# First tile's LayerNorm and last tile's final down pass, by 128-token chunks

### What is the reference?

```python
xn = layernorm(x)
q, k = l2norm(heads(xn @ Wq.T)), l2norm(heads(xn @ Wk.T))
v = heads(xn @ Wv.T)
attn = softmax(q @ k.T - slope_h * |pos_k - pos_q|, where 0 <= pos_k - pos_q < 128)
s = concat(attn @ v) @ Wo.T
h = silu(xn @ (w_gate / 127).T) * (xn @ (w_up / 127).T)
y = h @ (w_down / 127).T
out = x + s * silu(y)
```

### What does the change do?

At the start, the x of tile 0 comes in four DMAs of 128 tokens with a semaphore each in place of one DMA, and VectorE and ScalarE do statistics, root and scaling chunk by chunk; the weight casts wait for the second of the four chunks. At the end, the second down pass of the last tile has the chunks as the outer loop and all 24 k-steps inside, with a semaphore count for each chunk, on which the epilogue waits. For that its six weight slices are all in SBUF at once: four in the usual slots, and the last two (j = 10 and 11) in the XN buffer that no tile uses any more, which are now loaded ahead of slices 4 to 9.

```diff
--- before.py
+++ after.py
@@ -181,6 +181,12 @@
 
         XT_BANK = (4, 6, 5, 7)
 
+        def last_slot(j):
+
+            if j < 4:
+                return wd_slot(6 + j)
+            return XN[(LAST + 1) % 2][:, 2048 * (j - 4):2048 * (j - 4) + 2048]
+
         def first_wa(kind, eh):
 
             if kind == "k":
@@ -198,15 +204,18 @@
         wa_cast = {(nm, eh): mk(f"{nm}{eh}_cast") for nm in ATTN_W for eh in range(2)}
         gu_cast = [mk(f"gu_cast{i}") for i in range(8)]
         wd_cast = [mk(f"wd_cast{i}") for i in range(4)]
+        wl_ld = [mk(f"wl_ld{i}") for i in range(2)]
         wa_st = {(nm, eh): mk(f"{nm}{eh}_st") for nm in ATTN_W for eh in range(2)}
         gu_st = [mk(f"gu_st{i}") for i in range(8)]
         wd_st = [mk(f"wd_st{i}") for i in range(4)]
         x1_ld, xe0_ld = mk("x1_ld"), mk("xe0_ld")
+        x00_ld = [mk(f"x00_ld{i}") for i in range(4)]
         out_st = mk("out_st")
 
         xt_done, pj_done, kt_done = mk("xt_done"), mk("pj_done"), mk("kt_done")
         qk_done, av_done, at_done = mk("qk_done"), mk("av_done"), mk("at_done")
         wo_done, ga_done, up_done, dn_done = mk("wo_done"), mk("ga_done"), mk("up_done"), mk("dn_done")
+        dl_done = mk("dl_done")
 
         ln_rt, xn_ev, sq_done, rt_done, kt_ev, v_ev = (mk("ln_rt"), mk("xn_ev"), mk("sq_done"),
                                                        mk("rt_done"), mk("kt_ev"), mk("v_ev"))
@@ -389,6 +398,24 @@
                     for tc in range(TCN):
                         holder[4 * dh + tc] = (yg_done, 8 * g + 4 * dh + tc + 1)
 
+            def last_down():
+
+                for tc in range(TCN):
+                    take(4 + tc)
+                    for j in range(6):
+                        if tc == 0 and j < 4:
+                            d = 12 * LAST + 6 + j
+                            t.wait_ge(wd_ld[d % 4], 16 * (d // 4 - 2))
+                        elif tc == 0:
+                            t.wait_ge(wl_ld[j - 4], 16)
+                        for k in range(4):
+                            hc = 4 * j + k
+                            i = t.matmul(bank(4 + tc),
+                                         HID[:, 512 * hc + 128 * tc:512 * hc + 128 * tc + 128],
+                                         last_slot(j)[:, 512 * k:512 * k + 512],
+                                         start=(hc == 0), stop=(hc == HCN - 1))
+                    i.then_inc(dl_done, 1)
+
             t.wait_ge(id_ld, 16)
             xn_transpose(0)
             t.wait_ge(ones_done, 2)
@@ -429,13 +456,21 @@
                 if g + 2 < NTILES:
                     xn_transpose(g + 2)
                 down(g, 0, 1, 6)
-                down(g, 1, 0, 6)
+                if g < LAST:
+                    down(g, 1, 0, 6)
+                else:
+                    last_down()
 
         def act_program(a):
             def ln_root(g):
+                if g == 0:
+                    for tc in range(TCN):
+                        a.wait_ge(mv_done, tc + 1)
+                        a.activation(st(RSTD0 + tc), st(MV0 + 2 * tc + 1), AF.Sqrt,
+                                     bias=CST[:, 0:1]).then_inc(ln_rt, 1)
+                    return
                 a.wait_ge(mv_done, 4 * g + 4)
-                if g > 0:
-                    a.wait_ge(ln_ap, 4 * g)
+                a.wait_ge(ln_ap, 4 * g)
                 a.activation(st(RSTD0, 4), STAT[:, MV0:MV0 + 8].rearrange("p (t u) -> p t u", u=2)
                              [:, :, 1], AF.Sqrt, bias=CST[:, 0:1]).then_inc(ln_rt, 1)
 
@@ -528,8 +563,12 @@
                 fill(AFTER_WO)
 
             def epilogue(g, dh):
-                a.wait_ge(dn_done, 12 * g + 6 * dh + 6)
+                last = g == LAST and dh == 1
+                if not last:
+                    a.wait_ge(dn_done, 12 * g + 6 * dh + 6)
                 for tc in range(TCN):
+                    if last:
+                        a.wait_ge(dl_done, tc + 1)
                     n = 8 * g + 4 * dh + tc
                     o = 512 * (n % 2)
                     if n > 1:
@@ -581,13 +620,12 @@
             def ln_stats(g):
                 if g == 1:
                     v.wait_ge(x1_ld, 16)
-                elif g < 3:
-                    v.wait_ge(x0_ld, 16 if g == 0 else 32)
+                elif g == 2:
+                    v.wait_ge(x0_ld, 16)
                 else:
                     v.wait_ge(x_ld, 16 * (g - 2))
-                if g > 0:
-                    v.wait_ge(mv_done, 4 * g)
-                    v.wait_ge(ln_ap, 4 * g)
+                v.wait_ge(mv_done, 4 * g)
+                v.wait_ge(ln_ap, 4 * g)
                 for i in range(8):
                     v.bn_stats(st(BN0 + 6 * i, 6),
                                (XE if g == 1 else XL)[:, 512 * i:512 * i + 512]
@@ -597,11 +635,11 @@
                     v.bn_aggr(st(MV0 + 2 * tc, 2), st(BN0 + 12 * tc, 12)).then_inc(mv_done, 1)
 
             def ln_recip(g):
-                v.wait_ge(ln_rt, g + 1)
+                v.wait_ge(ln_rt, g + 4)
                 v.reciprocal(st(RSTD0, 4), st(RSTD0, 4)).then_inc(ln_rc, 1)
 
             def ln_apply(g, tc):
-                v.wait_ge(ln_rc, g + 1)
+                v.wait_ge(ln_rc, g + 4 if g > 0 else tc + 1)
                 if g == 1:
                     v.wait_ge(xt_done, tc + 1)
                 elif g > 1:
@@ -726,11 +764,22 @@
             for i in range(2):
                 v.memset(VP[i][:, :].rearrange("p (kc h c) -> p kc h c", kc=4, c=65)
                          [:, :, :, 64:65], 1.0).then_inc(ones_done, 1)
-            for g in range(2):
-                ln_stats(g)
-                ln_recip(g)
-                for tc in range(TCN):
-                    ln_apply(g, tc)
+            for at in range(5):
+                if at < 4:
+                    v.wait_ge(x00_ld[at], 16)
+                    for i in (2 * at, 2 * at + 1):
+                        v.bn_stats(st(BN0 + 6 * i, 6), XL[:, 512 * i:512 * i + 512]
+                                   ).then_inc(bn_done, 1)
+                    v.wait_ge(bn_done, 2 * at + 2)
+                    v.bn_aggr(st(MV0 + 2 * at, 2), st(BN0 + 12 * at, 12)).then_inc(mv_done, 1)
+                if at > 0:
+                    v.wait_ge(ln_rt, at)
+                    v.reciprocal(st(RSTD0 + at - 1), st(RSTD0 + at - 1)).then_inc(ln_rc, 1)
+                    ln_apply(0, at - 1)
+            ln_stats(1)
+            ln_recip(1)
+            for tc in range(TCN):
+                ln_apply(1, tc)
             norms("k", 0)
             v.wait_ge(eb_ld, 16)
 
@@ -814,6 +863,9 @@
                         projected("q", g, 0)
                 if d < 16:
                     s.wait_ge(wd_st[d % 4], 48)
+                if g == LAST and j > 9:
+                    s.dma_start(last_slot(j - 6), wT["wd"][j]).then_inc(wl_ld[j - 10], 16)
+                    return
                 s.wait_ge(dn_done, d - 3)
                 s.dma_start(wd_slot(d), wT["wd"][j]).then_inc(wd_ld[d % 4], 16)
 
@@ -821,7 +873,9 @@
                 s.dma_start(buf[:, :].rearrange("p (tc d) -> p tc d", tc=TCN), x_rows(g)
                             ).then_inc(sem, 16)
 
-            load_x(0, XL, x0_ld)
+            for tc in range(TCN):
+                s.dma_start(XL[:, 1024 * tc:1024 * tc + 1024], x_rows(0)[:, tc]
+                            ).then_inc(x00_ld[tc], 16)
             s.dma_start(IDT[:, :], id_in).then_inc(id_ld, 16)
             load_x(1, XE, x1_ld)
             store_wa("v", 0)
@@ -880,7 +934,11 @@
                     s.wait_ge(wo_done, 8 * g + 8)
                     load_wa("v", g + 2, 1)
                 refill(4)
-                for j in range(4, 12):
+                if g == LAST:
+                    s.wait_ge(up_done, HCN * LAST)
+                    load_wd(g, 10)
+                    load_wd(g, 11)
+                for j in range(4, 10 if g == LAST else 12):
                     load_wd(g, j)
 
         def gp_program(gp):
@@ -909,7 +967,7 @@
                     gp.wait_ge(wd_st[j % 4], 16 * (j // 4))
                 gp.dma_start(wd_slot(j), w_in["wd"][j]).then_inc(wd_cast[j % 4], 16)
 
-            gp.wait_ge(x0_ld, 16)
+            gp.wait_ge(x00_ld[1], 16)
             for kind in ("v", "k"):
                 for eh in range(2):
                     cast_wa(kind, eh)
```

### Where does the old version spend its time?

How to read it: one execution, slowest core, us unless ns; L and a number is a source line. 1 busy time by engine, 2 the same in 40 slices (tenths; PEclk the granted TensorE clock), 3 DMA queues, 4 the chain that set the end, 5 groups by cost and what they waited for, 6 DMA issues and landing times.

```text
span 3255.0 us, 58202 instructions; the slowest of 8 cores (3241.4 to 3255.0 us)
## 1 busy us (share of the span) xinstructions
PE 3150.6 (97%) x19328; PEld 1524.4 (47%) x19328; DVE 1578.2 (48%) x2884; ACT 1198.2 (37%) x2111; POOL 127.3 (4%) x228
## 2 busy tenths in 40 slices
PE   6887999999999999999999999999999999999998
PEld 3333444444444444444444444444444444445453
DVE  3541645536365453644546365453644536355453
ACT  3431533424243242533425344242433425334241
POOL 1110000000000000000000000000000000000000
PEclk9898999999999999999999999999999999999999
DMA  9999655465554745546455554645546455454443
GB/s 221 213 210 251 189 159 185 136 197 176 163 173 139 230 140 175 198 139 200 139 194 179 165 175 139 223 144 181 191 128 216 139 180 186 140 177 138 157 161 94
DMA packets 193725, 564.82 MB, mean 174 GB/s; under 512 B 21152, under 2 KB 21152, under 8 KB 176544
## 3 DMA queue, kind: packets, MB, share of 16 engines
q1 hardware_dynamic: 158624, 441.55, 43.4%
q0 software_dynamic: 34816, 119.55, 13.8%
HBM read 527.47 MB, written 60.82 MB: 181 GB/s over the span
## 4 chain that ended last, share of the span: by engine, by line
PE 92%; DMA 7%; issue 0%; DVE 0%; ACT 0%; POOL 0%; DVEq 0%; POOLq 0%; ACTq 0%; SPq 0%
PE psB L288 40%; PE psA L256 19%; PE psB L383 10%; PE psA L383 9%; PE psA L359 7%; PE psA L314 2%; PE psA L333 2%; PE psA L270 2%; DMA WGU<-wg 2%; DMA HID<-wk 1%; DMA WD<-wd 1%; DMA WA<-wq 1%; PE psA L344 1%; PE psB L238 1%; DMA wgT_s<-WGU 1%
## 5 line engine op out<-in xcount | busy, mean ns | idle before, releaser
L288 PE MATMUL psB<-XN,WGU 128*128 128x512 bf16 x6144 | 1391.2, 380 | 14.8 <-DMA WGU<-wg 14.6
L288 PEld LDWEIGHTS psB<-XN,WGU 128*128 128x128 bf16 x6144 | 582.9, 98 | 687.6 <-issue 18.0
L256 PE MATMUL psA<-WA,XN 128*128 128x512 bf16 x2944 | 649.8, 382 | 26.0 <-DMA WA<-wq 15.7
L665 DVE SCALAR_TENSOR_TENSOR HID<-TH,psB 128x512 bf16<-128x512 f32 x384 | 264.1, 688 | 579.3 <-ACT TH L500 573.2
L256 PEld LDWEIGHTS psA<-WA,XN 128*128 128x128 bf16 x2944 | 288.0, 98 | 382.6 <-issue 46.3
L500 ACT ACTIVATE TH<-psB 128x512 f32<-128x512 f32 x384 | 232.1, 604 | 601.7 <-PE psB L288 601.3
L656 DVE TENSOR_TENSOR HID<-psB,HID 128x512 bf16<-128x512 f32 x384 | 264.8, 689 | 219.3 <-PE psB L288 204.6
L513 ACT ACTIVATE PT<-psA 128x512 bf16<-128x512 f32 x496 | 256.0, 603 | 95.0 <-PE psA L314 94.8
L383 PE MATMUL psA<-WD,HID 128*128 128x512 bf16 x1024 | 230.1, 381 | 13.9 <-DMA WD<-wd 10.9
L459 ACT ACTIVATE SQ<-psA 128x512 f32<-128x512 f32 x256 | 152.2, 595 | 235.0 <-PE psA L256 209.8
L359 PE MATMUL psA<-WA,AOF 128*128 128x512 bf16 x1024 | 231.4, 379 | 0.0
(11 more groups left out here) (57 smaller groups left out, 1993.1 us busy)
## 6 DMA issues: line engine op xcount, KB each, us to landing
WGU<-wgT_s SPq DMA_DIRECT2D x360, 256.0 KB, 2.8
WGU<-wuT_s SPq DMA_DIRECT2D x360, 256.0 KB, 2.7
WD<-wdT_s SPq DMA_DIRECT2D x90, 512.0 KB, 5.7
WA<-wdT_s SPq DMA_DIRECT2D x90, 512.0 KB, 4.9
out<-XE POOLq DMA_DIRECT2D x128, 256.0 KB, 4.0
WA<-wqT_s SPq DMA_DIRECT2D x30, 1024.0 KB, 5.6
XE<-x POOLq DMA_DIRECT2D x15, 2048.0 KB, 13.8
WA<-woT_s SPq DMA_DIRECT2D x30, 1024.0 KB, 5.1
```

Source lines behind the costliest of these rows:

```text
L256: i = t.matmul(bank(tc), XN[g % 2][:, 512 * dc + 128 * tc:512 * dc + 128 * tc + 128], w[:, 512 * dc:512 * dc + 512], start=(dc == 0), stop ...
L288: i = t.matmul(bank(b), w[:, 128 * dc:128 * dc + 128], XN[g % 2][:, 512 * dc:512 * dc + 512], start=(dc == 0), stop=(dc == DCN - 1))
L665: v.scalar_tensor_tensor(hid, TH[:, o:o + 512], 1.0, bank(4 + hc % 2), ALU.add, ALU.mult).then_inc(gt_done, 1)
```

### What were the times without the change?

| | us |
|---|---|
| median of 3 runs | 3261.14 (3256.88 to 3265.83) |
| time of the profiled execution | 3256.86 |
| span of its slowest core, core 4 | 3255.0 (cores: 3241.4 to 3255.0) |
| TensorE matmul busy | 3150.6 (97%) |
| VectorE busy | 1578.2 (48%) |
| ScalarE busy | 1198.2 (37%) |

### What did the forecast say?

TensorE and then one serial tail were taken to bound the kernel's end, the DMA engines its first stage. Gains of 5.3 + 1 = 6.3 us gave 3261.1 - 6.3 = 3254.8, predicted as 3255 us, range 3247 to 3262.

### Faster or slower?

The kernel needs nearly the same time, 0.2% less.

| | us |
|---|---|
| before, median of 12 runs | 3261.26 |
| after, median of 12 runs | 3253.94 |
| ratio of after to before, with its 95% interval | 0.998 (0.9971 to 0.9989) |
| profiled execution after | 3254.05, spans of the cores 3238.7 to 3252.5 |

The change takes off 7.3 us by the medians, 0.2%, and 3.6 to 9.5 us by the interval.

What follows compares the result with a forecast made beforehand.

Steps and rivals of the forecast that it cites:

- 5.3 us at the end: Last down pass and tail: three of four epilogues run under the next chunk's matmuls, 5.3 us saved after one wait.
- 1 us at the start: First stage: weight casts issued at half of x, about 5 us earlier, were to win 1 us of idle DMA time.
- 6.6 us of epilogues: Tail: only one epilogue remains behind the last down pass, 10.11 - 3.54 = 6.6 us saved.
- 1.3 us of waiting for one weight slice: Last down pass: the first chunk wants a slice at 3220.9 that lands at 3222.1; TensorE waits about 1.3 us.
- the reason that the forecast named: First stage: DMA engines are full, share 1.01 from 25 to 43 us; earlier casts take share from other x transfers.
- the rival in which the first stage loses 15 us: First stage: reordered transfers delay tile 1's x and first stores, losing over 15 us, time near 3272; slower given 0.08.
- the one in which all of the head start carries through to 3250: Start: the casts' gain of about 5 us carries through whole, time near 3250; no separate chance given.

### Why was the prediction right, and where one term was not?

The measured 3253.94 us lies in the range of 3247 to 3262, 1 us from the 3255 that was forecast; the step is 0.2%, as forecast. That it lies so near is in part luck: of the two gains that were added up, 5.3 us at the end and 1 us at the start, the first was there and the second was not, and in two later sessions, each with the kernel before timed beside it, kernels with the same end gained 4.1 to 5.5 us.

The main cause of the gain is that three of the last tile's four final epilogues now run under matmuls. The tail, from the start of the last down pass to the end of the span, fell from 36.4 to 31.2 us on the mean of the eight cores, 5.2 us, and the change of that pass alone gave the same 31.2. With only the loop order of the pass put back, the early weight loads kept, the tail was 35.9 us and the kernel 6.6 us slower than the whole change in the same session (4.8 us by the mean span of the cores). So the loads make the order possible, and the order brings the time.

The forecast put this term together as 6.6 us of epilogues less 1.3 us of waiting for one weight slice, 5.3 us. In the profiled executions the time from the pass's end to the last store's issue went from 10.11 to 3.53 us, 6.6 less. The wait measured 1.02 us; the whole pass grew from 21.03 to 22.22 us, 1.2 more; and the end of the span came 0.3 us later behind the last store (5.84 against 5.55). 6.6 - 1.2 - 0.3 = 5.1. (The forecast's own figures, landing at 3222.1 and wanted at 3220.9, make its wait 1.2 us and not 1.3.) The one delay that could be foreseen was read from the code and a row: the slot of that slice is free only when the pass before has ended, and a slice took 3.8 us to land. The Trainium skill, page "Perfetto Trace Analysis", section "Matmuls", says that independent matmul groups should rotate through PSUM banks, so that the evacuation of one overlaps the matmuls of the next. The traces agree on the overlap, though both orders use the same four banks: where all four were complete together, no epilogue of the pass ran under its matmuls (tail 36.4 us), and where they were complete one after the other, three did (31.2 us).

The second term, 1 us won at the start, is the step that did not hold. Casts issued earlier and a first projection ready earlier were expected to win a part of the DMA engines' idle time in the first 12 us; their share there was 0.76 before and 0.75 after, so none of it was won. The first casts, issued 3.8 us earlier and not 5, took 19.2 us instead of 15.4. Tile 1's x took 30.1 us instead of 23.5, and ScalarE, with the root for that x ahead of the evictions of v in its program, held TensorE up for 6.5 us. With the start alone changed the kernel took 3251.8 us against 3251.4, and the mean of the cores' spans was 1.3 us longer. Its profile shows where the head start goes: by the mean of the eight cores the first projection, of v, began at 23.6 us instead of 25.1 with the old start, and the projection of q, which waits for a later cast, at 98.5 us with either. So the term is nothing, or a loss of about 1 us.

That the 6.5 us do not show in the time has the reason that the forecast named: the DMA engines are full in the first stage (share 1.01 from 25 to 43 us, and nine tenths or more in the first four of forty slices of the span; in the same four, and not only in three, TensorE is below nine tenths busy), and the bytes stay. TensorE's wait for the cast of wq was 15.7 us before, and 10.1 after. With the root put behind the evictions the new wait was gone, the wait for wq was 12.8 us, and the first stage ended at 312.5 us, against 312.7 with the whole change and 313.0 with the old start. The Trainium skill, page "DMA: Bandwidth & Descriptors", section "Issuing engines are not separate DMA queues", says that the DMAs of all issuing engines run on the same 16 DMA engines and interleave. The traces agree: the cast came through GpSimd's queue and tile 1's x through SyncE's, and the earlier cast went with a later x (30.1 us instead of 23.5). So the rival in which the first stage loses 15 us and the kernel ends near 3272 did not happen, nor the one in which all of the head start carries through to 3250.

What stays open: in the first session the median fell from 3260.0 to 3253.4, by 6.6 us, of which the tail explains 5.2, and the one profile of each kernel there showed the first stage 4.1 us longer after the change. Neither returned: the two later sessions show gains of 4.1 to 5.5 us for the kernels with the last pass by chunks, and first stages of 312.5 to 313.9 us whichever start they had. The interval of the first session, 3.6 to 9.5 us, contains the tail's 5.2 alone. Whether the start is neutral or costs about 1 us is not settled by these runs. The marks of the profiles say neutral. The mean spans of the cores, by their medians over the executions, hint at a loss where ScalarE's root stands ahead of the evictions: 1.3 us over the kernel before with the start alone changed, 1.1 us over it with the new start and the loops put back, and 3.7 us under it for the whole change, against 4.6 with the end alone, 4.4 with the root behind the evictions and 4.8 with the casts at the fourth chunk.

### What carries over to other kernels?

At the end of a kernel let the accumulation groups finish one after the other, so that only one epilogue stands behind the last matmul; count what the new order wants earlier (here one slice, 1.0 us). At a start where the DMA engines are already full, issuing a transfer earlier may only decide which other transfer comes later, as it did here: look for who waits for that one, and, where an engine takes its instructions in program order as ScalarE did here, also for what stands behind the wait.

### What did the runs show of the hardware?

After the wait of 6.48 us TensorE took 10.02 us for the next 32 matmuls, where the 64 of both halves had run through in 15.97 us before. The granted clock after that wait was 0.50, the lower of the two levels (1.2 GHz), from 40.1 to 46.0 us, in which 14 matmuls ran, and 0.98 from 46.0 to 50.0, in which 19 ran. The granted clock does not tell the whole of it: the first 11 matmuls of the projection, from 24.2 to 28.8 us, were as slow at a granted clock of 1.00, and so were the first 11 of the kernel before (25.0 to 29.2). After the wait of 1.02 us in the last pass four matmuls took 1.02 us, as the four before it (1.03).

The kernel before took 3260.0, 3251.4 and 3249.9 us by the medians of the three sessions, a spread of 10.1 us, about twice what the change brings.
